# The first layer's attention as one stream of groups: row scores three steps further ahead, one transpose per group for the maxima, and transfers that place them

## The edit

The three engines PE, DVE and ACT follow one common plan of steps (`all_groups`), in which the tail of a group is worked off within the first steps of the next one. The hardware loop is turned by three steps: an iteration runs from step 3 of one group to step 2 of the next.

- Row scores are taken three steps further ahead (`LEAD` = 3): step s of group g holds the row scores 4(s+3) to 4(s+3)+3, so that those of the next group end at step 12, and steps 13 to 15 hold the first ones of the group after it. Twelve row scores of group 1 run before the first step.
- `parts` runs once per group, at step 12, on all 32 columns; the layout of `max_parts` is now part by part.
- One transpose of 128 by 96 per group (`turn_shift`, after step 13) replaces 32; one copy by ACT (`copy_shift`, in step 14) takes it to a new tile, `max_rows`, with one row of 128 maxima per partition.
- Three transfers per group, issued by SP, write the 32 rows of each part into one row of `qT`: source 32 partitions by 128, destination one partition, 32 pieces of 128 bf16. The first score of a group waits for all three (`placed`).
- The last outputs of a group stand in step 0 of the next, its copy-out behind the exponentials of step 0, its transposes after step 1, its normalise after the maxima of step 2. The first half's transposes move from step 11 to step 9.

```diff
+    LEAD = 3
+    ROLL = 3
+    PLACED = 3 * 16
...
+        def rows_of(s, left):
+            ahead = [divmod(4 * (s + LEAD) + j, NU) for j in range(4)]
+            return [(1 + more, u) if 1 + more <= left else None for more, u in ahead]
+
+        def body(step, g, left):
+            for s in range(ROLL, 16):
+                step(g, None, s, left)
+            if left:
+                for s in range(ROLL):
+                    step(g + 1, g, s, left - 1)
+
+        def all_groups(engine, step):
+            for s in range(ROLL):
+                step(0, None, s, NG - 1)
+            with engine.Fori(0, NG - 2) as g:
+                body(step, g, 3)
+            body(step, NG - 2, 1)
+            body(step, NG - 1, 0)
...
-                    for qt in range(TB):
-                        i = pe.transpose(t_bf[96:99, qt, :], shift[:, j, qt, :], c.identb[:, :])
-                    i.then_inc(shT_done, 1)
+                    pe.transpose(t_bf[0:QK0, 0:P], shift[:, :, :], c.identb[:, :]).then_inc(shT_done, 1)
...
-                    if s == 0:
-                        pe.wait_ge(sh_copied, 4 * g + (j + 1))
+                    if u == 0:
+                        pe.wait_ge(placed, g * PLACED + PLACED)
...
+                def step(g, previous, s, left):
+                    rows = rows_of(s, left)
+                    for j in range(4):
+                        scores(g, s, j)
+                        if rows[j]:
+                            row_scores(g + rows[j][0], rows[j][1])
+                    if s > 0:
+                        outputs(g, s - 1)
+                    elif previous is not None:
+                        outputs(previous, 15)
+                    if s == 1 and previous is not None:
+                        turn_outputs(previous, 1, True)
+                    if s == 9:
+                        turn_outputs(g, 0, False)
+                    if s == 13 and left:
+                        turn_shift(g + 1)
...
+                for u in range(4 * LEAD):
+                    if u == 3:
+                        turn_shift(0)
+                    row_scores(1, u)
+                all_groups(pe, step)
+                outputs(NG - 1, 15)
+                turn_outputs(NG - 1, 1, False)
...
+                def step(g, previous, s, left):
+                    for row in rows_of(s, left):
+                        if row:
+                            maximum(g + row[0], row[1])
+                    if s == 12 and left:
+                        parts(g + 1)
+                    if s == 2 and previous is not None:
+                        normalise(previous, 1)
+                    if s == 10:
+                        normalise(g, 0)
...
-                    act.activation(q_g[QK0:ROWS0, g, j, :], t_bf[96:99, :, :], ACT.Copy).then_inc(sh_copied, 1)
+                    act.activation(shift_rows[0:QK0, :], t_bf[0:QK0, 0:P], ACT.Copy).then_inc(sh_copied, 1)
...
+                    for j in range(4):
+                        weight(g, s, j)
+                        if s == 14 and j == 0 and left:
+                            copy_shift(g + 1)
+                    if s == 0 and previous is not None:
+                        copy_out(previous, 1)
+                    if s == 8:
+                        copy_out(g, 0)
...
+            @block.sync
+            def _(sp):
+                for g in range(NG):
+                    sp.wait_ge(sh_copied, g + 1)
+                    for part in range(3):
+                        row = QK0 + part
+                        sp.dma_start(q_g[row:row + 1, g, :, :].rearrange("o h (t n) -> o (h t) n", n=P),
+                                     shift_rows[32 * part:32 * part + 32, :]).then_inc(placed, 16)
```

More of the change, by code:

```diff
@@ L606, in l0_attend @@
     NU = 64
[L608 removed]
+    LEAD = 3
+    ROLL = 3
+    FREE_S, FREE_W, FREE_O, FREE_T, FREE_A = 4, 2, 1, 2, 1
+    PLACED = 3 * 16
     BANK = [u % 3 for u in range(NU - 1)] + [1]
@@ L767, in _ @@
+                dve.sem_inc(att_done, FREE_A)
                 for u in range(NU):
                     maximum(0, u)
[L769 to L773, removed]
+                parts(0)
+                for u in range(4 * LEAD):
+                    maximum(1, u)
+                all_groups(dve, step)
+                normalise(NG - 1, 1)
@@ L775, in _, with weight @@
             @block.scalar
             def _(act):
[L777 to L785, removed]
-                    act.wait_ge(shT_done, 4 * g + (j + 1))
-                    act.activation(q_g[QK0:ROWS0, g, j, :], t_bf[96:99, :, :], ACT.Copy).then_inc(sh_copied, 1)
+                def weight(g, s, j):
+                    act.wait_ge(s_done, g * NU + (4 * s + j + 1))
+                    if j == 0:
+                        act.wait_ge(pv_done, g * 16 + (FREE_W + s - 1))
+                    act.activation(w[:, s % 2 * 4 + j, :], s_ps[:, BANK[4 * s + j], :], ACT.Exp, scale=HD ** -0.5
+                                   ).then_inc(w_done, 1)
@@ L789, in copy_out, with copy_shift @@
+                def copy_shift(g):
+                    act.wait_ge(shT_done, g + 1)
+                    if not (isinstance(g, int) and g == 0):
+                        act.wait_ge(placed, g * PLACED)
+                    act.activation(shift_rows[0:QK0, :], t_bf[0:QK0, 0:P], ACT.Copy).then_inc(sh_copied, 1)
                 def copy_out(g, qh):
@@ L792, in copy_out, with step @@
                     act.activation(outT[:, qh, :], o_ps[:, :], ACT.Copy).then_inc(o_copied, 1)
-                def group(g, ahead):
-                    for s in range(16):
-                        weights(g, s)
-                        if s == 8:
-                            copy_out(g, 0)
-                        if ahead and s in (5, 9, 13):
-                            place_shift(g + 1, s // 4 - 1)
-                    copy_out(g, 1)
-                    if ahead:
-                        place_shift(g + 1, 3)
+                def step(g, previous, s, left):
+                    for j in range(4):
[6 more added lines that the diff above has]
+                        copy_out(g, 0)
                 act.sem_inc(w_done, FREE_S)
                 act.sem_inc(o_copied, FREE_O)
-                for j in range(4):
-                    place_shift(0, j)
-                with act.Fori(0, NG - 1) as g:
-                    group(g, True)
-                group(NG - 1, False)
+                copy_shift(0)
+                all_groups(act, step)
+                copy_out(NG - 1, 1)
             @block.gpsimd
```

67 lines of the change are left out of this document (31 added, 36 removed).

## The program it belongs to

```python
qn = layernorm(q, ln_h_g, ln_h_b)
kn = layernorm(k, ln_h_g, ln_h_b)
logits = jnp.einsum('bhqd,bhkd->bhqk', qn, kn) / jnp.sqrt(jnp.float32(HD))
att = jax.nn.softmax(logits, axis=-1)
a = jnp.einsum('bhqk,bhkd->bhqd', att, v)
```

## Baseline

| | |
|---|---|
| median of the runs | 2504.79 us |
| the profiled execution's own time | 2503.57 us |
| its span in the trace | 2501.7 us |
| PE busy over the span | 2118.7 us, 85% |
| DVE busy | 1342.5 us, 54% |
| ACT busy | 1158.1 us, 46% |
| row maxima on DVE (L725) | 512 of 683 ns, 319.6 us busy |
| exponentials on ACT (L782) | 512 of 604 ns, 265.1 us busy |

### One profiled run, no edit

The page is one execution under the profiler, slowest core; times in us unless marked ns, Lnnn a source line. Parts: engine busy times, 40 slices in busy tenths (PEclk is TensorE's granted clock), DMA queues, the critical chain, the costliest instruction groups (busy, mean ns, idle before and its releaser), DMA issues. The chain is left out here.

```text
span 2501.7 us, 39422 instructions
## 1 busy us (share of the span) xinstructions
PE 2118.7 (85%) x10988; PEld 1367.4 (55%) x10988; DVE 1342.5 (54%) x2944; ACT 1158.1 (46%) x2316; POOL 707.8 (28%) x820
## 2 busy tenths in 40 slices
PE   5886899899985086999984789999979999997698
PEld 2543233323243044888874447777654577775587
DVE  5776788787505423443432766565536545542433
ACT  1664477677731010222221347777614577773222
POOL 1331000000010373001002507777700366662100
PEclk8786799999975558999997889999989899998899
DMA  7900000000010433778763201111100010112000
GB/s 214 288 1 1 1 0 0 0 0 0 0 38 1 142 117 111 226 224 257 223 191 93 77 3 41 43 51 51 43 9 0 8 31 22 31 30 70 0 18 17
DMA packets 184103, 167.19 MB, mean 67 GB/s; under 512 B 18787, under 2 KB 169685, under 8 KB 183766
## 3 DMA queue, kind: packets, MB, share of 16 engines
q1 hardware_dynamic: 171926, 136.73, 19.2%
q0 software_dynamic: 10720, 29.44, 3.7%
q10 hardware_dynamic: 1376, 0.02, 0.0%
HBM read 96.15 MB, written 61.60 MB: 63 GB/s over the span
## 5 line engine op out<-in xcount | busy, mean ns | idle before, releaser
L2430 POOL TENSOR_TENSOR w_rest<-work,w_head 128x512 fp32r<-128x512 f32 (+3 forms) x384 | 395.3, 1043 | 229.2 <-ACT w_head L2387 193.4
L725 DVE TENSOR_REDUCE half_max<-m_ps 128x1 f32<-128x512 f32 x512 | 319.6, 683 | 71.1 <-PE m_ps L645 69.5
L2276 DVE TENSOR_REDUCE piece_max<-m_ps 128x1 f32<-128x512 f32 (+3 forms) x384 | 202.4, 550 | 219.8 <-PE m_ps L2201 173.4
L782 ACT ACTIVATE weights<-s_ps 128x512 f32<-128x512 f32 x512 | 265.1, 604 | 70.7 <-PE s_ps L664 70.1
L2387 ACT ACTIVATE w_head<-work 128x512 fp32r<-128x512 f32 (+3 forms) x384 | 201.5, 525 | 110.3 <-PE o_ps L2237 103.8
L645 PE MATMUL m_ps<-kT,qT 96*128 (+1 forms) x512 | 211.9, 416 | 13.8 <-ACT weights L782 5.4
L2383 ACT ACTIVATE work<-s_ps 128x512 f32<-128x512 f32 (+3 forms) x384 | 187.7, 489 | 54.0 <-PE s_ps L2225 28.7
L664 PE MATMUL s_ps<-qT,kT 99*128 (+1 forms) x512 | 195.0, 391 | 20.9 <-ACT weights L782 20.5
L974 PE MATMUL ex_up_ps<-rowsT,ex_wgv 128*128 128x256 f32 (+1 forms) x768 | 177.9, 382 | 4.0 <-DMA ex_wo<-in_L_ffn_wo_dram 3.1
L2237 PE MATMUL o_ps<-w_head,lat_head 128*128 128x512 f32 (+3 forms) x384 | 172.9, 450 | 1.2 <-POOL w_rest L2430 1.2
L974 PEld LDWEIGHTS ex_up_ps<-rowsT,ex_wgv 128*128 128x128 f32 (+1 forms) x768 | 143.4, 187 | 27.6 <-issue 2.8
(11 more groups left out here) (369 smaller groups left out, 4318.8 us busy)
## 6 DMA issues: line engine op xcount, KB each, us to landing
slots<-zero SPq DMA_DIRECT2D x8, 3456.0 KB, 27.5
rows<-slots SPq DMA_DIRECT2D x64, 256.0 KB, 2.9
slots<-ex_out SPq DMA_DIRECT2D x64, 256.0 KB, 2.1
ex_wgv<-in_L_ffn_wg_dram SPq DMA_DIRECT2D x72, 176.0 KB, 2.8
ex_wgv<-in_L_ffn_wv_dram SPq DMA_DIRECT2D x72, 176.0 KB, 3.4
ex_wo<-in_L_ffn_wo_dram SPq DMA_DIRECT2D x72, 128.0 KB, 3.2
oT<-work SPq DMA_DIRECT2D x64, 128.0 KB
w_down<-l_inverse SPq DMA_DIRECT2D x32, 256.0 KB, 3.9
```

The lines of the kernel that those rows point to most:

```text
L725: dve.tensor_reduce(half_max[:, u // 16, u // 2 % 8, u % 2:u % 2 + 1], m_ps[:, BANK[u], :], AX.X, ALU.max).then_inc(max_done, 1)
L782: act.activation(w[:, s % 2 * 4 + j, :], s_ps[:, BANK[4 * s + j], :], ACT.Exp, scale=HD ** -0.5).then_inc(w_done, 1)
L2276: dve.tensor_reduce(piece_max[:, qt, k0 // 512:k0 // 512 + 1], m_ps[:, r % 2, 0:n], AX.X, ALU.max).then_inc(d["max_done"], 1)
L2430: pool.tensor_tensor(w_rest[:, s % 3, c0:512], w[:, s % 3, c0:512], w_head[:, s % 3, c0:512], ALU.subtract).then_inc(d["w_rest_done"], 1)
```

## Forecast, written ahead of the run

PE was taken to bound the plain step. Sixteen steps (45.5 us) plus side jobs made a 49.2 us period; with head, last period and rest the stage ended 50.1 us earlier: 2454.7 us, eight in ten between 2440 and 2473.

## Timing with the edit

Faster: a run takes 2.4% less time than it did.

The changed kernel takes 2443.78 us (median of 4 runs, 2442.04 to 2446.26), the kernel before 2504.86 (4 runs, 2504.68 to 2505.03): a ratio of 0.9758, with an interval from 0.9746 to 0.977. That is 61 us less; the forecast was 50 less, 2454.7, with a range from 2440 to 2473.

The account below looks back on a forecast made before the run.

Parts of the forecast that it names:

- The plain step: One step of the stream without side jobs: 2.85 us on PE from score to score; sixteen make 45.5 us.
- Copies, normalise, transposes, `turn_shift`: Side jobs per period: two output copies 0.4 us, two normalises 0.5, two times four transposes 0.96, single `turn_shift` on PE 0.1.
- The bank waits: Irregular bank entry u = 63: score 63 waits 0.48 us, row score 63 in step 12 about 0.45; together 0.93.
- The branch: The hardware loop's branch, 0.2 us per period; no row showed it by itself.
- The sum of the side jobs: Per period beyond sixteen plain steps: `parts` 0.6, bank waits 0.93, copies 0.4, transposes 0.96, normalise 0.5, `turn_shift` 0.1, branch 0.2.
- The last period: Period into the last group: eleven full steps 31.3 us, five without row scores 12.0, waits 2.7; together 46.0 us.
- The transfers: Group boundary: three 8 KB transfers land about 3.9 us after step 14's first score, needed at 6.2; hidden, 2.3 to spare.
- The head: Stage's start: first score at 273.8, 2.7 us earlier; clock up about 6.5 us after it; step 2's exponentials at 282.1.
- The slower rival: PE's clock stays at 0.50 into the steps, 5.11 us each against 2.85; two groups so give 2526 us; chance 0.03.
- the late transfers: Rival at group boundaries: one engine does all 96 pieces, last lands at 8.2 instead of 6.2; 2472 us, chance 0.11.
- the likeliest case: The forecast itself: period 49.2 us, time 2454.7 us, own range 2446 to 2463, chance 0.62.
- they cost nothing: Rival on the side jobs in the period: period 46.6 us, 16 us more gained, 2438 us; chance 0.12.

Follow-up runs that it names:

- either table load: Exponentials' table loaded in each iteration: at the drained boundary, against the drained-boundary kernel, 2454.18 us; in mid-stream, by one Sqrt added to the changed kernel, 2451.49 us.
- the added transposes: Changed kernel with three times 8 more transposes of 3 columns a group on PE, their results unused: 2453.59 us.
- the plain banks: Changed kernel with bank u modulo 3 throughout, without the irregular entry for u = 63: 2443.15 us.
- the two further versions: On the plain banks: output copies one exponential later and normalisation halves in two steps each, 2435.08 us; then that with `parts` spread over two steps, 2439.13 us.

## Review

### Why the prediction was right, and where it was off

The period of before comes down to the changed one in three steps: 55.25 to 49.97 with the single transpose, its transfers and the row scores ahead; 49.24 without the table load; 48.22 without the drained boundary. That is 5.3, 0.7 and 1.0. The last step is between kernels that differ in that one thing; the one before it also moves the place where the loop turns over, since that is what brings the load. What goes with the single transpose is three quarters of the gain; by itself, taken back in the stream, it was 4.6. The forecast didn't need this split, since it built the new period up from a plain step.

- *The plain step*, 2.85 on PE, held throughout.
- *Copies, normalise, transposes, `turn_shift`*: 0.4, 0.5, 0.96 and 0.1 forecast; 0.4, 0.46 and 0.78 measured, and the last not seen apart from `parts`. `parts`: 0.6, and 0.63 with it.
- *The bank waits*, 0.93, are the step that was mis-sized: 0.33 for score 63 (0.48 forecast) and next to nothing for row score 63 (0.45), because `parts` stands behind that maximum and PE waits for VectorE in any case: 0.46 and 0.22 in two steps with that bank, 0 and 0.63 without it. I had added two waits of which one covers the other.
- *The branch*, 0.2: nothing shows; the step behind it takes a plain 2.85 (429.01 to 431.86).
- The sum of the side jobs is 2.65 instead of 3.7, the period 48.2 instead of 49.2: six us over the six full periods. The last period was 45.59 us (573.65 to 619.24; 46.0 forecast), the last group's rest 37.63 (37.7). That the last period came so near is in part luck: my sum left `parts` out of it, which still stands at its step 12 (3.31 us there too), and the other jobs came out smaller.
- *The transfers* are hidden, but with 1.75 us to spare, not 2.3: an issue takes 0.59 instead of 0.39, a landing 1.8 instead of 1.4. The run with less lead shows the edge. The Trainium skill's "DMA: Bandwidth & Descriptors", section "Rules for kernel authors", holds that transfers under 64 KB pay mostly overhead. The trace agrees (1.8 us for 8 KB, where 256 KB of another stage, `slots<-ex_out`, land in 2.1), but three of them overlap: the first score in that run came 3.24 us after the first issue, and three landings one after the other would be 5.4.
- *The head*: the first score came 46.2 us after the first row score (46.4 forecast). Step 2's exponentials came after 52.9 (54.7 forecast), since the clock rose 3.4 us after the first score and not 6.5. I had taken that distance over from before, and five of the runs above bear it out: with a drained boundary, with either table load, with the added transposes and with the plain banks, the clock rose 6.3 to 6.6 us after the first score, and step 2's exponentials came after 54.0 to 54.5. In the two further versions it rose after 3.3 and 3.8, as in the changed kernel. So the 1.8 us that the head gained over the forecast are luck of the execution.
- *The slower rival's price*, 5.11 us a step, was misread: from 279.68 to 284.79 there are five scores, the last of step 0 among them. Step 1 alone took 4.28 (280.51 to 284.79 in the timeline of before), its last part at the higher clock. By that, 32 such steps would have cost some 46 us or a little more (an estimate, 32 × 1.43), about the whole gain and not clearly slower.

With these sizes the end moves from 50.1 less to 58.5 less: 6.1 from the periods, 0.4 from the last one, 1.8 from the head, 0.1 from the end. The medians differ by 2.6 us more than the stage; that lies outside it, where I had forecast no difference and where profiled executions differ among themselves (1785.2 to 1790.6 us behind the stage, longest in the kernel before). Of the rivals, the late transfers didn't come, nor did the lower clock. The sum fell between the likeliest case and "they cost nothing".

### What to carry to other kernels

Build a changed period up from a plain step and price each side job where rows show it already; but where two waits on the same engine overlap, take the longer and don't add them. Don't price a stall by its pauses: the drained boundary's step was 2.2 us longer and cost 1.0, because 0.9 of it was work that other steps then lacked and 0.3 was made up; a load of 1.28 cost 0.7 to 0.9. Before a copy or a reduction is made smaller, look at where it stands: one exponential later, copy and transposes together cost 0.48 instead of 0.60, and the normalisation in two steps cost nothing.

### What the runs showed of the hardware

- A table load didn't use the pause ahead of its exponential: it followed the wait for the score (0.77 and 1.24 us of idle time, then 1.28), and the exponential began 0.02 us after it.
- A transfer of 8 KB from 32 partitions into one took SP 0.59 us to issue and landed in 1.8; three overlapped.
- The clock of the head rose 3.4 us after the first score in the changed kernel's profiled execution and 6.3 to 6.6 us after it in five others with nearly the same head, in which step 2's exponentials came 1.1 to 1.7 us later. The projections ahead of the stage varied by up to 7 us between executions, with a clock of 0.50 to 0.68 from 31 to 60 us. What decides it stays open.
